# Two groups of nine and seven sequences in a mixture-of-experts kernel with linear attention

## The chip, the core and the metric

The kernel runs on one NeuronCore of a Trainium2 chip. Its engines are TensorE (PE), VectorE (DVE), ScalarE (ACT), GpSimd (POOL), which here issues indirect DMAs only, and SyncE (SP), which issues all other DMAs. Each engine works through its own program in order and waits for semaphores of the others. The metric is the device time of one execution in microseconds.

## The reference

x holds 16 sequences of 512 tokens of 128 elements. Each sequence is normalised, and linear attention and a mixture of experts are added to it:

```python
xn = layernorm(x)
# attention: 16 heads of 8, chunks of 32 tokens, causal
q, k, v = split(xn @ W_qkv.T)
q, k = (elu(q) + 1) * D ** -0.5, elu(k) + 1
num = causal prefix of k (x) v, times q ;  den = causal prefix of k, times q
attn = (num / max(den, 1e-6)) @ W_out.T
# experts: 32 experts, 4 for each token
t = rmsnorm(xn) * norm_scale
vals, idx = top_k(t @ gate_w.T + gate_b, 4);  w = softmax(vals)
h = swiglu(w1[e] @ t + b1[e])          # for each of a token's experts e
out = sum over e of w[e] * (w2[e] @ h + b2[e])
x + attn + out
```

## The kernel before

The work runs in four stages, each written out engine by engine, with an order made by hand.

*Routing* (lines 686 to 1128). `route` calls one `step` for each of the 16 sequences: gate, top 4, softmax, rank of each token within its expert, row number of each token in its expert's segment. It calls them for two groups of eight, and after each group calls `tables(g)`: the count of rows for each expert is summed by TensorE from `carry`, VectorE makes from it `padtab` (where zero rows go) and clears `carry`. After the second group VectorE also makes the tables `rowtab` and `wtab`, which say for each tile of 256 rows where its rows and its weights lie. GpSimd scatters the token rows (line 446), 16 indirect DMAs for each sequence, into `expert_rows` of the group. SP writes pads of zeros behind each expert's rows (line 270), those of group 0 between the spills of the second group, those of group 1 ahead of the first loads of attention.

*First attention* (five sequences, `EARLY`). `sequence` in the PE and DVE programs has eight parts (`prefix`, `outer`, `with_q`) per sequence. In position `p` the sequence worked on is `ORDER[p]`: 14, 15, 0, 1, 2 and so on.

*Expert tiles* (line 881 on TensorE). 192 tiles, 96 of each group. SP loads a tile's rows two bodies of four tiles ahead and stores its result. GpSimd waits for all stored tiles of a group, then gathers each sequence's 64 rows of results per partition in 16 indirect DMAs (line 466), in the order `GATHER_ORDER`: 0 to 7, 14, 15, 8 to 13. `BUFFERS` names the buffer that each one goes to. In the second half of the tiles VectorE adds the rows of sequences 0, 1 and 2 (`in_tiles`).

*Second attention* (positions 5 to 15). ScalarE weighs the gathered rows of a sequence (`weigh`, line 596) at places that `weighed_in` fixes: sequence 3 in position 5, 4 in 6, 5 in 7, sequences 14 and 6 in position 8, 7 in 9, 15 in 10, then 8, 9, 10, 11, 12 in positions 11 to 15. The first one of a position stands on ScalarE right behind `k_sums`, ahead of `q_features`, `repeat_reciprocals` (line 581) and `kv_features` (line 561). VectorE adds them one position later (`finish`), in the order `FINISH_ORDER`. The last sequence, 13, is not weighed: `last_rows` adds its 16 rows with their weights on VectorE (line 1219), at the very end.

```python
def weighed_in(p):
    return {EARLY: (3,), 8: (SEQS - 2, 6), 9: (7,), 10: (SEQS - 1,)}.get(
        p, () if p < EARLY else (p - 2,) if p < 8 else (p - 3,))
```

Of the kernel before, what the change touches and what calls it, by code (L numbers as in the profile page):

```python
# [24 lines left out]
P = 128  # L25
# [5 lines left out]
GSEQ = SEQS // GROUPS  # L31
FT = 256
SUB = FT // P
CAP = GSEQ * L
# [17 lines left out]
W_PART = NE * WROW // GSEQ  # L52
# [20 lines left out]
def build(nc, x, consts, params, gate_b, b2, weights, out):  # L73
    ds = bass.ds
    xs = [nc.dram_tensor(f"expert_rows{g}", [(NE + 1) * SEG, E], F32).ap() for g in range(GROUPS)]
    yd = [nc.dram_tensor(f"expert_out{g}", [NT * FT, E], F32).ap() for g in range(GROUPS)]
# [4 lines left out]
    with ExitStack() as ctx:  # L81
# [64 lines left out]
        carry = sb("carry", [P, NE], BF16)  # L146
# [79 lines left out]
        last_step = sem("last_step")  # L226
# [12 lines left out]
        LN_STEPS, TOP_STEPS, TAB_STEPS = 16, 11, 9  # L239
# [3 lines left out]
        GROUP_PARTS = GSEQ * SEQ_PARTS  # L243
        PADS = 8
        BODIES = NT // UNROLL
# [48 lines left out]
        def route(step, loop, tables, pause=lambda: None):  # L294


            for g in range(GROUPS):
                last = g == GROUPS - 1
                for u in range(SLOTS):
                    step(g, g * GSEQ + u, u, u, SLOTS)  # L300
                if g == 0:
                    pause()
                    for u in range(SLOTS):
                        step(g, SLOTS + u, u, u, SLOTS)
                with loop(g * GSEQ // 2 + (1 if g else 2), (g + 1) * GSEQ // 2 - last) as i:
                    for u in range(SLOTS):
                        step(g, i * 2 + u, u, SLOTS, SLOTS)
                if last:
                    for u in range(SLOTS):
                        step(g, SEQS - SLOTS + u, u, SLOTS, SLOTS - 1 - u)  # L310
                tables(g)
# [5 lines left out]
        def _(sp):  # L317
# [33 lines left out]
            with sp.Fori(0, GSEQ // 2) as i:  # L351
# [4 lines left out]
            sp.wait_ge(pads_ready, 1)  # L356
            with sp.Fori(GSEQ // 2, SEQS // 2 - 1) as i:
                for u in range(2):
                    store_xc(i * 2 + u, u)
                    pad(sp, mybir.EngineType.SP, 0, (i * 2 + (u - GSEQ)) * (NE // GSEQ), NE // GSEQ, pads_done[0])  # L360
            for j in range(GSEQ - 2, GSEQ):
                pad(sp, mybir.EngineType.SP, 0, j * (NE // GSEQ), NE // GSEQ, pads_done[0])
            sp.wait_ge(pads_ready, 2)
            for k in range(NE // PADS):
                pad(sp, mybir.EngineType.SP, 1, k * PADS, PADS, pads_done[1])
# [14 lines left out]
            for u in range(2):  # L380
                sp.wait_ge(spilled[u], 16 * (SEQS // 2))
                sp.wait_ge(q_spilled[u], 16 * (SEQS // 2))
            for p in range(SLOTS, EARLY + SLOTS):
                load_q(p)
                load_xn(p)

            def move(load, store):

                if load:
                    g, i = load  # L390
                    rows = table(rowtab[0:1, ds(i * UNROLL + g * NT, UNROLL)], mybir.EngineType.SP, NE * SEG)
                for q in range(UNROLL):
                    if load:
                        g, i = load
                        sp.wait_ge(ft_done, i * UNROLL + (g * NT + q + 1))
                        sp.dma_start(xin[q], xs[g][ds(rows[q], FT), :].rearrange("(p s) e -> p (s e)", p=P)
                                     ).then_inc(xs_loaded[q], 16)
                    if store:
                        g, i = store
                        sp.wait_ge(y_ready, ready(i * UNROLL + (g * NT + q)))  # L400
# [5 lines left out]
            for g in range(GROUPS):  # L406
                sp.wait_ge(dummy_done, 16 * GROUPS)
                sp.wait_ge(pads_done[g], 16 * NE)
                for u in range(2):
                    sp.wait_ge(scattered[g][u], 16 * TPS * TOPK * GSEQ // 2)  # L410
                sp.wait_ge(tabs_ready, 1)
                for i in range(LAG):
                    move((g, i), (g - 1, BODIES - LAG + i) if g else None)
                for i in range(BODIES - LAG):
                    move((g, i + LAG), (g, i))
            for i in range(BODIES - LAG, BODIES):
# [3 lines left out]
            for p in range(EARLY, SEQS):  # L420
# [3 lines left out]
                for j in finished_in(p):  # L424
                    store_fin(j)
            store_fin(FINISH_ORDER[-2])
            last = FINISH_ORDER[-1]
            for i, (t, count) in enumerate(((0, TPS - 1), (TPS - 1, 1))):
                sp.wait_ge(last_step, (i + 1) * TOPK)
                sp.dma_start(out_d[:, last * TPS + t:last * TPS + t + count, :],  # L430
                             xres[:, last * L + t * E:last * L + (t + count) * E].rearrange("p (t e) -> p t e", t=count)
                             ).then_inc(fin_stored, 16)
            sp.wait_ge(fin_stored, 16 * (SEQS + 1))
# [3 lines left out]
        def _(pool):  # L437

            for g in range(GROUPS):
                for j in range(GSEQ):  # L440
                    s = g * GSEQ + j
# [8 lines left out]
            for g in range(GROUPS):  # L450
                for u in range(2):
                    pool.wait_ge(scattered[g][u], 16 * TPS * TOPK * GSEQ // 2)
            for j, s in enumerate(GATHER_ORDER):
                if j % GSEQ == 0:
                    for q in range(UNROLL):
                        pool.wait_ge(y_stored[q], 16 * (BODIES * (j // GSEQ + 1) + 1))
# [7 lines left out]
                for c in range(TPS * TOPK):  # L464
                    n = s * TPS * TOPK + c
                    pool.indirect_dma_start(  # L466
                        out=yg[buf][:, c * E:(c + 1) * E], out_offset=None, in_=yd[s // GSEQ][:, :],
# [8 lines left out]
        def _(act):  # L476
# [65 lines left out]
            route(step, act.Fori, lambda g: None, second_part)  # L542
# [59 lines left out]
            for s in range(EARLY):  # L602
# [7 lines left out]
                if s == 0:  # L610
                    act.wait_ge(w_loaded, 16 * GSEQ)
# [56 lines left out]
            for s in range(EARLY, SEQS):  # L668
# [9 lines left out]
                for j in weighed_in(s)[1:]:  # L678
                    weigh(j)

# [696 lines left out]
```

## Time and profile before

| what | us |
|---|---|
| median of 3 runs (lowest, highest) | 748.55 (747.61, 753.09) |
| the profiled execution's own time | 752.27 |
| its span, first to last instruction | 750.2 |
| PE busy | 682.5 (91%) |
| DVE busy | 663.3 (88%) |
| ACT busy | 500.9 (67%) |
| POOL busy | 518.4 (69%) |
| mean granted clock of TensorE | 0.974 |

Busy time is the union of an engine's instructions; matmuls are pipelined, so it is no measure of peak. By the time of the first instruction of each stage, routing ends and attention begins near 150 us, the tiles begin near 240 us and the second attention near 544 us.

### The profile page before, as it was taken

Reading aid. Unit: us, or ns where it says so; the run is one execution under the profiler, and the core shown is the slowest. Engines: PE = TensorE matmul, PEld = TensorE weight load, DVE = VectorE, ACT = ScalarE, POOL = GpSimd, SP = SyncE. Lnnn points to the kernel's source line nnn. Section 1 sums busy time; section 2 is a strip of 40 time slices with the busy share of each in tenths; the row PEclk is TensorE's granted clock in tenths of the full one; section 3 lists DMA queues with packets and bytes.
Section 4 is the critical chain, followed back from the end, with each engine's and each line's share of the span. In section 5 each row is a group of like instructions: output and inputs, shape, how many; then the busy total and the mean of one; then the engine's idle time right before and its main releaser. Section 6 shows DMA issues by size and latency. Waiting matters only on the chain.

```text
span 750.2 us, 18978 instructions
## 1 busy us (share of the span) xinstructions
PE 682.5 (91%) x5350; PEld 589.0 (79%) x5350; DVE 663.3 (88%) x1841; ACT 500.9 (67%) x1355; POOL 518.4 (69%) x516
## 2 busy tenths in 40 slices
PE   0829989799998999999999999999799999999994
PEld 0516556489997899889899889999788988998893
DVE  5788899778787999999999999999668999999998
ACT  2638878435232989889989888989755575555550
POOL 0077777777777777777716777777777777777770
PEclk9968999999999999999999999999989999999998
DMA  7536666263223677677667777777632333333221
GB/s 243 186 115 219 224 247 233 101 244 131 76 80 100 199 226 225 203 228 225 212 191 215 220 214 223 228 221 222 185 110 74 92 93 106 104 107 102 65 66 48
DMA packets 101695, 123.82 MB, mean 165 GB/s; under 512 B 16992, under 2 KB 82912, under 8 KB 101600
## 3 DMA queue, kind: packets, MB, share of 16 engines
q1 hardware_dynamic: 85216, 89.09, 37.4%
q0 software_dynamic: 16384, 33.59, 14.8%
q8 instruction: 44, 0.72, 0.4%
q14 instruction: 51, 0.42, 0.2%
HBM read 60.48 MB, written 62.13 MB: 163 GB/s over the span
## 4 chain that ended last, share of the span: by engine, by line
PE 80%; DVE 11%; issue 5%; ACT 1%; DMA 1%; DVEq 1%; SPq 0%; ACTq 0%
PE bank L802 16%; PE ob L901 11%; PE kvb L891 11%; PE bank L894 11%; PE bank L884 6%; PE ob L819 5%; PE kvb L761 4%; PE bank L792 3%; PE bank L786 3%; PE bank L828 2%; PE ob L844 2%; PE ob L814 1%; DVE i L1051 1%; PE ob L836 1%; ACT xn L481 1%
## 5 line engine op out<-in xcount | busy, mean ns | idle before, releaser
L446 POOL DMA_INDIRECT expert_rows<-xr,sidx x256 | 259.6, 1014 | 118.5 <-issue 81.2
L466 POOL DMA_INDIRECT xr<-expert_out,gidx x128 | 126.7, 990 | 55.8 <-issue 38.4
L901 PEld LDWEIGHTS ob<-wslot,tiles_c 128*128 128x128 f32 x768 | 110.1, 190 | 17.7 <-DVE tiles_c L1299 4.8
L466 POOL DMA_INDIRECT W<-expert_out,gidx x96 | 100.1, 1043 | 29.3 <-issue 29.3
L901 PE MATMUL ob<-wslot,tiles_c 128*128 128x128 f32 x768 | 117.9, 276 | 0.5 <-DVE tiles_c L1299 0.5
L891 PE MATMUL kvb<-tiles_a,wslot 128*128 128x256 f32 x384 | 115.0, 381 | 0.7 <-issue 0.7
L894 PE MATMUL bank<-tiles_a,wslot 128*128 128x256 f32 x384 | 114.2, 379 | 0.0
L1288 DVE TENSOR_SCALAR tiles_b<-kvb,wslot 128x256 f32<-128x256 f32 x192 | 92.6, 482 | 16.1 <-PE kvb L891 15.2
L622 ACT ACTIVATE wslot<-W 128x386 f32 x192 | 100.0, 521 | 0.3 <-issue 0.3
L1291 DVE TENSOR_SCALAR tiles_c<-bank,wslot 128x256 f32<-128x256 f32 x192 | 92.7, 483 | 0.0
L628 ACT ACTIVATE tiles_a<-bank 128x256 f32<-128x256 f32 x192 | 73.1, 381 | 23.7 <-PE bank L894 17.8
L638 ACT ACTIVATE tiles_b<-tiles_b 128x256 f32<-128x256 f32 x192 | 79.9, 416 | 11.0 <-DVE tiles_b L1288 3.1
L894 PEld LDWEIGHTS bank<-tiles_a,wslot 128*128 128x128 f32 x384 | 73.0, 190 | 9.8
L1299 DVE SCALAR_TENSOR_TENSOR tiles_c<-tiles_c,tiles_b 128x256 f32<-128x256 f32 x192 | 80.5, 420 | 0.0
L643 ACT ACTIVATE yo<-ob 128x256 f32<-128x256 f32 x192 | 73.2, 381 | 2.6 <-PE ob L901 2.6
L884 PE MATMUL bank<-cst,xin 128*128 128x128 f32 x384 | 73.3, 273 | 1.4 <-DVE xres L1203 0.8
L802 PE MATMUL bank<-cst,xin 128*128 128x128 f32 x512 | 69.8, 280 | 2.3 <-DVE xin L1170 2.0
L802 PE MATMUL bank<-cst,tiles_c 128*128 128x128 f32 x512 | 68.6, 283 | 0.4 <-DVE tiles_c L1170 0.4
L802 PEld LDWEIGHTS bank<-cst,xin 128*128 128x128 f32 x512 | 63.2, 191 | 7.1 <-DVE xin L1170 5.4
L802 PEld LDWEIGHTS bank<-cst,tiles_c 128*128 128x128 f32 x512 | 62.7, 194 | 4.6 <-DVE tiles_c L1170 2.8
L891 PEld LDWEIGHTS kvb<-tiles_a,wslot 128*128 128x128 f32 x384 | 58.0, 191 | 1.3 <-issue 1.1
L884 PEld LDWEIGHTS bank<-cst,xin 128*128 128x128 f32 x384 | 48.4, 142 | 2.2 <-DVE xres L1203 1.0
(163 smaller groups left out, 1302.3 us busy)
## 6 DMA issues: line engine op xcount, KB each, us to landing
xin<-expert_rows SPq DMA_DIRECT2D x192, 128.0 KB
expert_out<-yo SPq DMA_DIRECT2D x192, 128.0 KB
expert_rows<-zeros SPq DMA_DIRECT2D x66, 128.0 KB, 1.8
spill<-xc SPq DMA_DIRECT2D x28, 256.0 KB, 2.3
xc<-spill SPq DMA_DIRECT2D x28, 256.0 KB, 3.1
W<-weights SPq DMA_DIRECT2D x8, 772.0 KB
expert_rows<-xr,sidx POOLq DMA_INDIRECT x256
out<-xres SPq DMA_DIRECT2D x15, 256.0 KB
```

The costliest lines, as they stand in the source:

```text
L446: pool.indirect_dma_start(out=xs[g][:, :], out_offset=bass.IndirectOffsetOnAxis(ap=sidx[:, n:n + 1], axis=0), in_=xr[:, s * L + t * E:s * ...
L466: pool.indirect_dma_start(out=yg[buf][:, c * E:(c + 1) * E], out_offset=None, in_=yd[s // GSEQ][:, :], in_offset=bass.IndirectOffsetOnAxis ...
L622: act.activation(wslot[q], W[:, ds(col, WROW)], ACT.Copy).then_inc(w_ready, 1)
L638: act.activation(silu[q % 2], glu[q % 2], ACT.Silu, scale=ALPHA).then_inc(silu_ready, 1)
L802: m = pe.matmul(AB[r % 2][:, e * P:(e + 1) * P], kv[r % KVS][:, e * P:(e + 1) * P], tri, start=True, stop=True)
L884: m = pe.transpose(XTB[q % 2][:, i * P:(i + 1) * P], xin[q][:, i * E:(i + 1) * E], ident)
L891: pe.matmul(GLB[q % 2][:, 0:FT], wslot[q][:, 0:FF], xT[q], start=True, stop=True).then_inc(g_done, 1)
L894: pe.matmul(LNB[q % 2][:, 0:FT], wslot[q][:, FF:2 * FF], xT[q], start=True, stop=True).then_inc(l_done, 1)
L901: m = pe.matmul(YB[q % 2][:, i * E:(i + 1) * E], hid[q % 2][:, i * P:(i + 1) * P], wslot[q][:, 2 * FF:2 * FF + E], start=True, stop=True)
L1288: TS(glu[u], GLB[u][:, 0:FT], wslot[q][:, WROW - 2:WROW - 1], LIMIT, ALU.add, ALU.min).then_inc(glu_ready, 1)
L1291: TS(lin[u], LNB[u][:, 0:FT], wslot[q][:, WROW - 1:WROW], LIMIT + 1.0, ALU.add, ALU.min).then_inc(lin_ready, 1)
L1299: STT(hid[u], lin[u], 1.0 - LIMIT, silu[u], ALU.max, ALU.mult).then_inc(h_ready, 1)
```

## The change

The groups become nine and seven sequences (0 to 8, 9 to 15), with 104 and 88 tiles. `carry` gets a column block for each group, so the routing goes through all sequences without a break, and the counts of both groups are made once, at its end. All pads are written by SP behind the spills, in batches between the loads of attention. The table operations become eleven steps, one in each part of the first sequences of attention, and TensorE turns the tables in the second one, into the bank `OB`. The rows of sequences 0, 1 and 2 are added within the tiles eight in eleven tiles rather than two in three, from the 20th tile after group 0. The last sequence's rows are weighed on ScalarE and added by TensorE into the bank in which the projection accumulates; VectorE then adds that bank once. `weighed_in`, `FINISH_ORDER` and `BUFFERS` stay.

```diff
-GSEQ = SEQS // GROUPS
+GSEQ = (9, 7)
+START = (0, GSEQ[0], SEQS)
-GATHER_ORDER = (*range(GSEQ), SEQS - 2, SEQS - 1, *range(GSEQ, SEQS - 2))
+GATHER_ORDER = (*range(GSEQ[0]), SEQS - 2, SEQS - 1, *range(GSEQ[0], SEQS - 2))
 FINISH_ORDER = (0, 1, 2, 3, 4, 5, SEQS - 2, 6, 7, SEQS - 1, *range(8, SEQS - 2))
-IN_TILES, AFTER = (0, 1, 2), 18
+IN_TILES, AFTER = (0, 1, 2), 19
+TABLES_IN = 1
 BUFFERS = (0, 1, 2, 3, 4, 0, 1, 2, *range(5, 11), 3, 4)
-NT = -(-((CAP * TOPK + NE * (FT - 1)) // FT) // UNROLL) * UNROLL
-TILES = GROUPS * NT
+NT = [-(-((n * L * TOPK + NE * (FT - 1)) // FT) // UNROLL) * UNROLL for n in GSEQ]
+FROM = (0, NT[0])
+TILES = sum(NT)
...
-        carry = sb("carry", [P, NE], BF16)
+        carry = sb("carry", [P, GROUPS, NE], BF16)
...
-            k, at = divmod(n - NT - AFTER, 3 * TPS * TOPK // 2)
-            return [(IN_TILES[k], 2 * (at // 3) + at % 3)] if 0 <= k < len(IN_TILES) and at % 3 < 2 else []
+            k, at = divmod(n - NT[0] - AFTER, 22)
+            return [(IN_TILES[k], 8 * (at // 11) + at % 11)] if 0 <= k < len(IN_TILES) and at % 11 < 8 else []
...
+            middle = GSEQ[0] // 2
+            for first, end in ((SLOTS, middle), (middle + 1, SEQS // 2 - 1)):
+                with loop(first, end) as i:
                     for u in range(SLOTS):
+                        step(0 if end == middle else 1, i * 2 + u, u, SLOTS, SLOTS)
+                if end == middle:
                     for u in range(SLOTS):
-                        step(g, SEQS - SLOTS + u, u, SLOTS, SLOTS - 1 - u)
-                tables(g)
+                        step(group(2 * middle + u), 2 * middle + u, u, SLOTS, SLOTS)
+            for u in range(SLOTS):
+                step(1, SEQS - SLOTS + u, u, SLOTS, SLOTS - 1 - u)
+            tables()
...
+            sp.wait_ge(pads_ready, 1)
+            pads(0, 1)
             for p in range(SLOTS, EARLY + SLOTS):
                 load_q(p)
                 load_xn(p)
+                if p < SLOTS + 3:
+                    pads(3 * (p - SLOTS) + 1, 3 if p < SLOTS + 2 else 1)
...
+            sp.wait_ge(fin_first, SEQS)
+            sp.dma_start(out_d[:, last * TPS:(last + 1) * TPS, :],
+                         cols(xres, last, L).rearrange("p (t e) -> p t e", t=TPS)).then_inc(fin_stored, 16)
             store_fin(FINISH_ORDER[-2])
...
             for j, s in enumerate(GATHER_ORDER):
-                if j % GSEQ == 0:
+                g = 0 if s < START[1] else 1
+                if j in START:
                     for q in range(UNROLL):
-                        pool.wait_ge(y_stored[q], 16 * (BODIES * (j // GSEQ + 1) + 1))
+                        pool.wait_ge(y_stored[q], 16 * (sum(BODIES[0:g + 1]) + 1))
...
+            for n in range(TPS * TOPK):
+                if n % TOPK == 0:
+                    act.wait_ge(last_loaded[n // TOPK], 16 * TOPK)
+                row = yg[gathered_in(last)[0]][:, n * E:(n + 1) * E]
+                i = act.activation(row, row, ACT.Copy, scale=wts[:, ds(last * (TPS * TOPK) + n, 1)])
+                if n % TOPK == TOPK - 1:
+                    i.then_inc(last_weighed, 1)
...
+            def tables():
+                pe.wait_ge(carry_ready, SEQS + 1)
+                pe.wait_ge(tr_done, SEQS + SLOTS)
+                pe.wait_ge(xnT_ready, SEQS + SLOTS)
+                pe.matmul(TABB[:, 0:GROUPS * NE], ones[:], carry[:].rearrange("p g n -> p (g n)"),
+                          start=True, stop=True).then_inc(cnt_done, 1)
                 for b in range(2):
                     project_kv(0, 0, b)
+
+            def turn_tables():
                 pe.wait_ge(tab_step, TAB_STEPS)
+                pe.wait_ge(fin_first, TABLES_IN)
                 for k in range(2 * GROUPS):
-                    m = pe.transpose(TABB[0:1, k * P:(k + 1) * P], tcol[:, 5 + k // GROUPS, k % GROUPS:k % GROUPS + 1], ident)
+                    m = pe.transpose(OB[0:1, k * P:(k + 1) * P], tcol[:, 5 + k // GROUPS, k % GROUPS:k % GROUPS + 1], ident)
                 m.then_inc(tabT_done, 1)
-                pe.wait_ge(tabs_ready, 1)
...
+                if s == TABLES_IN:
+                    pe.wait_ge(tabs_ready, 1)
...
+            def add_last_rows(s):
+                pe.wait_ge(rdT_ready, SEQS)
+                for n in range(TPS * TOPK):
+                    t, k = divmod(n, TOPK)
+                    if k == 0:
+                        pe.wait_ge(last_weighed, t + 1)
+                    pe.matmul(OB[:, t * P:(t + 1) * P], ident, yg[gathered_in(s)[0]][:, n * E:(n + 1) * E],
+                              start=(n == 0), stop=False, skip_group_check=True)
...
+                    if s * HALVES + r < TAB_STEPS:
+                        table_step(s * HALVES + r)
+                    if s == TABLES_IN and r == HALVES - 3:
+                        copy_tables()
...
             for k in range(SUMS):
+                if k == SUMS - 1:
+                    finish_first(SEQS - 1)
                 finish(FINISH_ORDER[-2], k)
-            finish_first(SEQS - 1)
-            last_rows(FINISH_ORDER[-1])
```

## Rows read from the trace of the kernel before

**Rows 1.** The page's busy times: us, share of the span, instructions.

```profile
PE 682.5 (91%) x5350; PEld 589.0 (79%) x5350; DVE 663.3 (88%) x1841; ACT 500.9 (67%) x1355; POOL 518.4 (69%) x516
```

**Rows 2.** Stretch: length, each engine's busy us, granted clock, DMA share, GB/s.

```profile
738.90:750.20 11.30, 1.16 (x8) 0.97 (x8) 8.79 (x22) 0.00 (x0) 0.00 (x0) 0.76 0.23 70
```

**Rows 3.** Timeline of POOL (start, us, operation, idle before): scatters, gathers.

```profile
377.50 0.98 POOL L446 DMA_INDIRECT expert_rows<-xr,sidx  x1 [0.30 <-issue]
395.51 0.97 POOL L466 DMA_INDIRECT xr<-expert_out,gidx  x1 [17.04 <-DMA expert_out<-yo]
...
600.70 1.25 POOL L466 DMA_INDIRECT W<-expert_out,gidx  x1 [0.30 <-issue]
...
730.91 0.94 POOL L466 DMA_INDIRECT routing<-expert_out,gidx  x1 [0.30 <-issue]
```

**Rows 4.** Timeline of ACT in position 8 of attention.

```profile
603.21 4.78 ACT L596 ACTIVATE W<-W,wts 128x128 f32<-128x128 f32 x16
...
609.64 0.63 ACT L581 ACTIVATE kcs<-dn 128x512 f32<-128x512 f32 x1 [0.47 <-DVE dn L1192]
```

**Rows 5.** Chain of waits in the routing (start, us, what): sequences 5, 7, 10.

```profile
72.80 0.29 DVE routing L1035
...
84.93 0.29 DVE routing L1035
...
106.18 0.29 DVE routing L1035
```

**Rows 6.** Timeline of all engines where attention begins.

```profile
145.23 0.18 PE L744 MATMUL bank<-carry,ones 128*128 128x32 bf16 x1
...
148.29 0.63 ACT L565 ACTIVATE oh<-oh 128x512 f32<-128x512 f32 x1
...
150.69 1.97 PE L786 MATMUL bank<-cst,tiles_b 128*128 128x128 f32 x8 [1.45 <-DVE wtab L1126]
```

**Rows 7.** Groups by line, 168.6 to 238 us: busy, mean ns, idle before.

```profile
L1158 DVE SCALAR_TENSOR_TENSOR tiles_b<-kvb,oh 128x512 f32<-128x512 f32 x3 | 2.1, 690 | 4.5 <-ACT oh L565 4.5
```

**Rows 8.** Timeline of SP's queue: pads, then the first tile's loads.

```profile
149.76 17.35 SPq L270 DMA_DIRECT2D expert_rows<-zeros  x26
...
236.14 8.22 SPq L396 DMA_DIRECT2D xin<-expert_rows  x9
```

**Rows 9.** Timeline of PE: the same matmul of tiles 88 and 96.

```profile
377.21 0.60 PE L891 MATMUL kvb<-tiles_a,wslot 128*128 128x256 f32 x2
...
389.44 0.60 PE L891 MATMUL kvb<-tiles_a,wslot 128*128 128x256 f32 x2
```

**Rows 10.** DMA issues: count, KB each, median us from issue to landing.

```profile
spill<-xc SPq DMA_DIRECT2D x28, 256.0 KB, 2.3
...
routing<-expert_out,gidx POOLq DMA_INDIRECT x32, 2.5
```

**Rows 11.** Timeline of PE in position 8: turned denominators, then next sums.

```profile
613.31 0.60 PE L836 MATMUL ob<-cst,kcs 128*128 128x128 f32 x4
...
615.53 1.16 PE L786 MATMUL bank<-cst,tiles_b 128*128 128x128 f32 x8
```

**Rows 12.** Timeline of DVE in position 8: next k features, next sm.

```profile
614.25 0.69 DVE L1158 SCALAR_TENSOR_TENSOR tiles_b<-kvb,oh 128x512 f32<-128x512 f32 x1 [1.01 <-ACT oh L565]
...
619.06 0.55 DVE L1256 TENSOR_TENSOR sm<-bank,cst 128x387 f32<-128x387 f32 x1
```

**Rows 13.** Stretches after the tiles, columns as in Rows 2.

```profile
544.30:549.00 4.70, 4.65 (x22) 4.68 (x23) 1.88 (x3) 0.41 (x1) 3.48 (x4) 0.50 0.67 207
549.00:551.40 2.40, 2.37 (x16) 2.18 (x15) 1.39 (x3) 1.75 (x7) 1.79 (x3) 0.76 0.24 71
```

**Rows 14.** Timeline of all engines at the end.

```profile
735.76 0.60 ACT L588 ACTIVATE rdT<-ob 128x512 f32<-128x512 f32 x1 [2.19 <-PE ob L836]
...
743.13 5.04 DVE L1219 SCALAR_TENSOR_TENSOR xres<-routing,wts,xres 128x128 f32<-128x128 f32 x16
```

**Rows 15.** Chain of waits at the end: the projection's matmuls.

```profile
709.29 0.89 PE ob L844 x8
```

More of the change, by code:

```diff
@@ L294, in route, with group @@
         def route(step, loop, tables, pause=lambda: None):
[L297 to L302, printed above, removed]
+            def group(s):
+                return 0 if s < GSEQ[0] else 1
+            for u in range(SLOTS):
+                step(0, u, u, u, SLOTS)
+            pause()
+            for u in range(SLOTS):
+                step(0, SLOTS + u, u, u, SLOTS)
+            middle = GSEQ[0] // 2
+            for first, end in ((SLOTS, middle), (middle + 1, SEQS // 2 - 1)):
+                with loop(first, end) as i:
                     for u in range(SLOTS):
[L304 to L305 removed]
+                        step(0 if end == middle else 1, i * 2 + u, u, SLOTS, SLOTS)
+                if end == middle:
                     for u in range(SLOTS):
[L307 to L311 removed]
+                        step(group(2 * middle + u), 2 * middle + u, u, SLOTS, SLOTS)
+            for u in range(SLOTS):
+                step(1, SEQS - SLOTS + u, u, SLOTS, SLOTS - 1 - u)
+            tables()
         block = ctx.enter_context(nc.Block())
@@ L355, in _, with pads @@
                     sp.dma_start(part, weights[:, ds(i * (2 * W_PART) + u * W_PART, W_PART)]).then_inc(w_loaded, 16)
-            sp.wait_ge(pads_ready, 1)
-            with sp.Fori(GSEQ // 2, SEQS // 2 - 1) as i:
+            with sp.Fori(W_PARTS // 2, SEQS // 2 - 1) as i:
                 for u in range(2):
                     store_xc(i * 2 + u, u)
[L360 to L365, printed above, removed]
+            def pads(first, count):
+                for n in range(first, first + count):
+                    g, k = divmod(n, NE // PADS)
+                    pad(sp, mybir.EngineType.SP, g, k * PADS, PADS, pads_done[g])
             def load_xn(p):
@@ L425, in _ @@
                     store_fin(j)
+            last = FINISH_ORDER[-1]
+            sp.wait_ge(fin_first, SEQS)
+            sp.dma_start(out_d[:, last * TPS:(last + 1) * TPS, :],
+                         cols(xres, last, L).rearrange("p (t e) -> p t e", t=TPS)).then_inc(fin_stored, 16)
             store_fin(FINISH_ORDER[-2])
[L427 to L433, printed above, removed]
+            sp.wait_ge(fin_stored, 16 * SEQS)
         @block.gpsimd
@@ L439, in _ @@
             for g in range(GROUPS):
-                for j in range(GSEQ):
-                    s = g * GSEQ + j
+                for j in range(GSEQ[g]):
+                    s = START[g] + j
                     pool.wait_ge(sidx_ready, s + 1)
@@ L679, in _ @@
                     weigh(j)
+            last = FINISH_ORDER[-1]
+            for n in range(TPS * TOPK):
[5 more added lines that the diff above has]
+                    i.then_inc(last_weighed, 1)
         @block.tensor
@@ L731, in step @@
                               start=False, stop=False, skip_group_check=True)
-                pe.wait_ge(carry_ready, s + (1 + g))
-                pe.matmul(R, ones[:], carry[:].unsqueeze(1).broadcast_to([P, TPS, NE]),
+                pe.wait_ge(carry_ready, 1 if isinstance(s, int) and s == START[g] else s + 1)
+                pe.matmul(R, ones[:], carry[:, g, :].unsqueeze(1).broadcast_to([P, TPS, NE]),
                           start=False, stop=True, skip_group_check=True).then_inc(rank_done, 1)
@@ L844, in project_out @@
                     m = pe.matmul(OB[:, t * P:(t + 1) * P], attT[:, t * P:(t + 1) * P], prm[:, P_OUT:P_OUT + E],
-                                  start=True, stop=True)
+                                  start=not rows_added, stop=True, skip_group_check=rows_added)
                 m.then_inc(o_done, 1)
@@ L1000, in ranks, with count @@
                    ALU.mult).then_inc(rank_read, 1)
-            def count(s):
+            def count(g, s):
                 dve.wait_ge(top_step, s * TOP_STEPS + TOP_STEPS)
-                TT(carry[:], carry[:], msum[:], ALU.add).then_inc(carry_ready, 1)
+                TT(carry[:, g, :], carry[:, g, :], msum[:], ALU.add).then_inc(carry_ready, 1)
             def rank(s, u):
@@ L1043, in choose @@
                 if before:
-                    count(s - 1)
+                    count(g - 1 if isinstance(s, int) and s == START[g] else g, s - 1)
                 dve.wait_ge(top_step, c + 2)
@@ L1128, in first_step, with copy_tables @@
+            def copy_tables():
+                dve.wait_ge(tabT_done, 1)
+                rows = OB[0:1, :].rearrange("p (k g j) -> p k g j", k=2, g=GROUPS)
+                for g in range(GROUPS):
+                    dve.tensor_copy(rowtab[0:1, FROM[g]:FROM[g] + NT[g]], rows[:, 0, g, 0:NT[g]])
+                    i = dve.tensor_copy(wtab[0:1, FROM[g]:FROM[g] + NT[g]], rows[:, 1, g, 0:NT[g]])
+                i.then_inc(tabs_ready, 1)
             def first_step(g, s, u, before, after):
```

155 lines of the change are left out of this document (71 added, 84 removed).

## Prediction

> **What bounds the kernel now.** I read the page's busy times first, then the table by stretch, then the chain of waits. TensorE (PE) is busy 91% of the span and ScalarE (ACT) 67% [rows 1]; after 738.9 us TensorE works only 1.16 us [rows 2]. So the last 11.3 us are not TensorE's, and in attention and the tiles whatever makes it wait adds to the time. Two queues run beside it. GpSimd (POOL) issues scatters and gathers almost without a break, some 20 us for each sequence, in program order [rows 3]. ScalarE does strictly what comes next in its program: weighing gathered rows (line 596) stands ahead of the copies that attention needs [rows 4].
>
> **Removing the break.** In the routing, the step of sequence 5 begins its line 1035 at 72.80, sequence 7 at 84.93, sequence 10 at 106.18 [rows 5]. An undisturbed step is (84.93 − 72.80)/2 = 6.06 us; the three steps over the break take 21.25 us. With no count, no copy and no cleared carry between sequences 7 and 8, three steps are 18.2: saved 3.1 us (from 2.0, if going from straight code back into a loop stays dear, to 4.2, if straight steps are quicker).
>
> **Tables into attention.** TensorE's count matmul starts at 145.23; the first sums of attention, at 150.69, wait for features that VectorE makes behind the tables [rows 6]. ACT's exponential ends at 148.29 + 0.63 = 148.92. Without the tables VectorE makes the features there and the sums start at about 149.7: saved 1.0 us. The work comes back. Eleven table steps of 0.15 to 0.35 us stand in VectorE's order in the first two sequences, four small copies in the second. From the third part on they fit: VectorE waits 1.5 us a sequence for ACT's exponential (4.5 us in three) [rows 7]. Early in a sequence TensorE follows VectorE closely, so I charge 0.5 us for the early steps and 0.4 us for the four transposes, 0.9 in all (from 0.3, all hidden, to 2.0, nearly all serial). The pads move behind the spills on SP's queue: 64 of them at the present pace (26 in 17.35 us, [rows 8]) end near 191 us, the tiles need them at 236; hidden. Their loads for the next sequences wait at most 16 us behind pads and stay ahead of use.
>
> So the tiles begin 3.1 + 1.0 − 0.9 = 3.2 us earlier. Call this shift D; it moves tiles, gathers and attention alike. The tile loop itself stays 192 tiles (104 + 88 for 96 + 96) and I cost it at nothing: the in-tile rows are as many, and the last scatter, issued at 377.50 whatever the routing does [rows 3], is now due 12 us later. With equal groups the tiles would come to need it about 3 us sooner.
>
> **Nine and seven.** This is where I expect the loss. The first gather waits for the last tile of group 0 to be stored; it starts at 395.51 [rows 3]. Eight tiles take 389.44 − 377.21 = 12.23 us [rows 9], so it starts 12.2 us later (less D). Also GATHER_ORDER puts all nine sequences of group 0 ahead of sequence 14, which becomes the tenth gathered, not the ninth. The tenth's last gather is issued at 600.70 now [rows 3]; a gather lands 2.5 us after its issue [rows 10], so 603.2. After: 603.2 + 12.2 + 0.3 (a little more of it in attention, where gathers are slower) = 615.7 − D. But weighed_in and FINISH_ORDER are unchanged: ACT weighs sequence 14 first thing in position 8 of attention, at 603.21 − D [rows 4]. It waits 12.5 us. Behind it on ACT stand the next q features, the repeated reciprocals, the next k features. Now the weighing starts at 603.21 and the reciprocals follow at 609.64, of which 0.5 us was idle [rows 4]; after, they start at about 622.1 and end at 622.7. TensorE's turn of the denominators, at 613.31, moves to 622.8 [rows 11]: 9.5 us late, all of it idle. The k features follow on ACT in 1.6 us, so VectorE's at 614.25 move to 624.3, 10.0 us late, and its chain to the next sm at 619.06 [rows 12] would be 10.0 late too, at 629.1.
>
> The clock adds to this. After the idle stretch at 540 us the granted clock is 0.50, the 1.2 GHz level, and is back to full only near 550, 5.8 us after work began at 544.3 [rows 13]. After 9.5 us of nothing I expect the same: the transposes, prefix, numerators of some 2.2 us between 613.31 and 615.53 [rows 11] take 4.2, and the sums' first part is slow too, so VectorE gets the sums at about 629.9 in place of 629.1. In all the stall costs 11 us (from 9.5, TensorE's lateness with no clock loss, to 14, half clock for 7 us with the chain behind it serial). The Trainium skill (TensorE: Matmul & The Clock Gate, What's actually happening) states that half rate is the resting state and that work lifts it; the rows at 540 to 550 agree, and by that page, as by the rows, the stall is 11 rather than 10.
>
> **The tail.** Now, after TensorE ends at 738.9, VectorE finishes sequence 12, adds attention's output, and adds 16 rows in 5.04 us from 743.13 to 748.17 [rows 14]; the last store follows and the span ends at 750.2. After, ACT is free at 735.76 + 0.60 = 736.4 [rows 14]; with the stall the gathers are in by then. It weighs 16 rows in 4.78 us, the price of line 596 [rows 4]: 741.2. TensorE adds them with 16 float32 matmuls; four such with their weights take 0.89 us (line 844, [rows 15]), so 3.6 us from 738.9: 742.5. The projection takes 0.9 (743.4), VectorE's add 0.7 (744.1), the last add of sequence 12 another 0.7 (744.8). Two stores of 256 KB follow; one such lands in 2.3 us [rows 10], the second queues behind the first: near 748.0. Saved 2.2 us (from 0.8, if TensorE drops to half clock, to 2.9).
>
> **Sum.** −3.2 + 11.0 − 2.2 = +5.6 us on the profiled span of 750.2. That execution took 752.27 us in all, 3.7 above the median of the runs shown; put on the median, 748.55 + 5.6 = 754.2 us, 0.7% more.
>
> **Rivals.** *Slower by over 1%.* The gathers ahead of sequence 14 run slower than I let them. It is decided where the stall passes 12.9 us, that is where ten sequences' gathers take 2 us more than the 207.7 us they take now from 395.51 to 603.2. The last sequences run at (730.91 − 600.70)/6 = 21.7 us each; those up to 600.70 at 205.2 us for 159 gathers, 20.6 for 16. At the slower pace for half of the ten the stall is 11 + 5.5 = 16.5 us and the time 759.7. For it: VectorE's attention work and GpSimd overlap more when gathers start later. Against: only 12 us of gathering move from tiles to attention, which at those paces is 0.6 us, and 0.3 of it I have counted. The Trainium skill (SBUF — State Buffer, SBUF: two separate sides) states that GpSimd and some VectorE forms share a port that one holds while the other waits, so descriptors can come late; the two paces above would bear that out, no run here separates it.
>
> *The wait is absorbed.* If ACT did not stop (gathers 12 us faster, or started earlier), the last gather would be the bound: landed at 733.4 + 12.2 = 745.6, then weighing of the last part 1.2, adds 0.9, projection 0.9, two adds 1.4, stores 3.2: 753.2, 3.0 later than now. Total −3.2 + 3.0, about 748.4. For it: ACT is idle a third of the time. Against: its order is fixed and the gathers' pace is steady.
>
> *Faster by over 1%.* It needs 7.5 us. With the break at 4.2, the tables at 1.0 for nothing, the tail at 2.9 and no stall, it is 8.1 us, 740.4. This wants both no wait for sequence 14 and gathers that end early; the 12.2 us of [rows 9] speak against both.
>
> **Chances.** Forecast (751 to 756) 0.50; slower rival, with whatever else makes the stall over 12.9, 0.33; absorbed (744 to 751) 0.11; faster 0.06. A change under about 1% can't be told from none in this kernel: faster 0.06, same 0.61, slower 0.33. For the range I leave out the faster case, a part of the absorbed one and the far end of the slower: 748 to 760.
>
> **What would show it.** Line 1035 at even steps of 6 us through sequences 7 to 10. The sums of attention some 4 us earlier at the first sequence, the first tile 3 us earlier. The first gather near 404.5. In position 8 of attention an ACT wait of about 12 us ahead of line 596's counterpart, released by a gather into W, TensorE idle beside it for 9.5 us and the clock at 0.50 after. A tail of about 9 us after the last numerators. If ACT shows no such wait, the forecast is wrong in its largest term; if the wait is there but TensorE does not idle, ACT had slack that I missed.

## The result, and the profile after

The changed kernel takes 756.76 us (median of 7 runs, 755.77 to 758.8) against 748.55 before; the medians lie 8.2 us apart. The ratio by the runs is 1.0095, with a 95% interval of 1.008 to 1.0111. The profiled execution took 757.83 us, its span 756.0.

Busy times have hardly moved against [rows 1]; the page's chain has. Busy times of the changed kernel (us, share, instructions), then its chain's shares by engine:

```profile
PE 687.1 (91%) x5381; PEld 593.3 (78%) x5381; DVE 657.1 (87%) x1823; ACT 506.0 (67%) x1371; POOL 522.1 (69%) x516
...
PE 53%; POOL 21%; issue 11%; DVE 11%; ACT 2%; DMA 1%; DVEq 1%; POOLq 0%; ACTq 0%; SPq 0%
```

The same line of the page of the kernel before:

```profile
PE 80%; DVE 11%; issue 5%; ACT 1%; DMA 1%; DVEq 1%; SPq 0%; ACTq 0%
```

A fifth of the span now hangs on GpSimd's issues (21% in a second profile of this kernel, 34% in a third). The chain of waits of the changed kernel (start, us, what), first in the routing, then where it leaves GpSimd, then at the end:

```profile
84.90 0.29 DVE routing L1068
...
102.50 0.29 DVE routing L1068
...
607.43 0.95 POOL W L474
609.93 2.50 DMA W<-expert_out,gidx
612.45 1.32 ACT W L604 x5
613.92 3.31 ACT W L604 x11
618.98 1.12 PE ob L855 x4
...
747.27 3.77 PE ob L865 x32
751.03 0.91 PE ob L873 x8
751.94 0.02 issue
751.97 0.69 DVE xres L1248
```

Sequences 7 and 10 now stand 17.60 us apart where [rows 5] have 21.25. In the middle the last gather of sequence 14 lands at 612.43, ScalarE weighs it, TensorE turns the denominators: that is the new wait. At the end TensorE adds the last rows. The timelines of the changed kernel give the places of [rows 6], [rows 3] and [rows 4]: first sums of attention, GpSimd, and ScalarE in position 8 of attention (start, us, operation, idle before):

```profile
146.16 1.02 PE L803 MATMUL bank<-cst,tiles_b 128*128 128x128 f32 x7 [2.51 <-issue]
...
379.43 0.95 POOL L453 DMA_INDIRECT expert_rows<-xr,sidx  x1 [0.30 <-issue]
403.30 1.22 POOL L474 DMA_INDIRECT xr<-expert_out,gidx  x1 [22.92 <-DMA expert_out<-yo]
609.93 0.94 POOL L474 DMA_INDIRECT W<-expert_out,gidx  x1 [0.30 <-issue]
...
596.77 0.88 ACT L582 ACTIVATE kcs<-bank,sm 128x128 f32<-128x128 f32 x3
612.45 4.78 ACT L604 ACTIVATE W<-W,wts 128x128 f32<-128x128 f32 x16 [14.80 <-DMA W<-expert_out,gidx]
...
618.32 0.61 ACT L589 ACTIVATE kcs<-dn 128x512 f32<-128x512 f32 x1
```

ScalarE is done with the k sums at 597.65 and waits 14.80 us; the reciprocals end at 618.93, where [rows 4] have 610.27. TensorE beside it, where [rows 11] have 613.31 and 615.53:

```profile
606.73 1.05 PE L819 MATMUL bank<-cst,xin 128*128 128x128 f32 x8
618.98 1.12 PE L855 MATMUL ob<-cst,kcs 128*128 128x128 f32 x4 [11.20 <-ACT kcs L589]
...
623.18 2.02 PE L803 MATMUL bank<-cst,tiles_b 128*128 128x128 f32 x8
```

Two stretches of the changed kernel (columns as in [rows 2]): behind the wait, and the tail.

```profile
747.27:756.00 8.73, 4.66 (x40) 4.47 (x40) 3.96 (x6) 2.17 (x8) 0.00 (x0) 0.93 0.30 90
611.37:625.02 13.65, 6.04 (x38) 5.40 (x39) 5.26 (x9) 12.54 (x38) 10.60 (x11) 0.50 0.19 54
```

The granted clock is 0.50 (1.2 GHz) for 13.65 us around the wait's end; the tail is 8.73 us where [rows 2] have 11.30.

Position by position (start of TensorE's sums, in us of each profile; the last three columns are of three profiles of the changed kernel):

| | before | first | second | third |
|---|---|---|---|---|
| sums of position 8 | 598.12 | 592.43 | 592.42 | 590.67 |
| weighing of sequence 14 starts | 603.21 | 612.45 | 611.19 | 610.73 |
| sums of position 10 | 634.48 | 642.89 | 640.93 | 640.02 |
| position 8 to 10 | 36.36 | 50.46 | 48.51 | 49.35 |
| span | 750.2 | 756.0 | 754.3 | 753.2 |

The changed kernel comes to position 8 earlier by 5.7 to 7.5 us, loses 12.2 to 14.1 there and ends later by 3.0 to 5.8. The column before is of one execution, 3.7 us above the median of its kernel, so the ends lie closer here than the medians do.

### The profile page after: what moved, and what is told of

Its sections match the earlier page's. It is cut to its first block, busy times and chain, and to the rows that moved or that the text cites. A ratio compares the mean times of both kernels' runs of the same rounds, so it can differ in the third digit from the quotient of the medians.

```text
span 756.0 us, 19024 instructions
## 1 busy us (share of the span) xinstructions
PE 687.1 (91%) x5381; PEld 593.3 (78%) x5381; DVE 657.1 (87%) x1823; ACT 506.0 (67%) x1371; POOL 522.1 (69%) x516
## 4 chain that ended last, share of the span: by engine, by line
PE 53%; POOL 21%; issue 11%; DVE 11%; ACT 2%; DMA 1%; DVEq 1%; POOLq 0%; ACTq 0%; SPq 0%
POOL xr L474 14%; PE bank L819 12%; PE ob L933 6%; PE kvb L923 6%; PE bank L926 6%; POOL W L474 4%; PE ob L836 4%; PE bank L916 3%; PE kvb L778 3%; PE bank L809 2%; POOL routing L474 2%; PE bank L803 2%; PE ob L873 2%; PE bank L845 1%; PE ob L831 1%
## 5 line engine op out<-in xcount | busy, mean ns | idle before, releaser
L453 POOL DMA_INDIRECT expert_rows<-xr,sidx x256 | 262.7, 1026 | 117.3 <-issue 79.6
L1323 DVE TENSOR_SCALAR tiles_b<-kvb,wslot 128x256 f32<-128x256 f32 x192 | 92.7, 483 | 14.8 <-PE kvb L923 14.1
```

Source lines behind the costliest of these rows:

```text
L453: pool.indirect_dma_start(out=xs[g][:, :], out_offset=bass.IndirectOffsetOnAxis(ap=sidx[:, n:n + 1], axis=0), in_=xr[:, s * L + t * E:s * ...
L1323: TS(glu[u], GLB[u][:, 0:FT], wslot[q][:, WROW - 2:WROW - 1], LIMIT, ALU.add, ALU.min).then_inc(glu_ready, 1)
```

## Experiments

Ratios are to the kernel before on the same chip, with 95% intervals. The theory: ScalarE's wait for sequence 14 costs what the routing saves and more, since gathers begin at the end of group 0's tiles. Its rivals: the gathers as such are slow, the groups need not be uneven, or the clock is the main cost.

**Gather sequence 14 ahead of sequence 8.** GpSimd then waits for both groups' tiles before the ninth gather.

```diff
-GATHER_ORDER = (*range(GSEQ[0]), SEQS - 2, SEQS - 1, *range(GSEQ[0], SEQS - 2))
+GATHER_ORDER = (*range(8), SEQS - 2, SEQS - 1, *range(8, SEQS - 2))
...
-                if j in START:
+                if j in (0, 8):
```

> The changed kernel with sequences 14 and 15 gathered ahead of sequence 8; nothing else. Theory (ScalarE waits for the gather of sequence 14, 14.8 us, and the stall costs about 14 us): sequence 14 is in 21 us earlier, the wait is gone, TensorE does not idle in position 8, attention ends near 733 us; but the last gather still ends near 741.5 us, so the tail becomes bound by it and the span is near 750 us: same as the kernel before, about 6 us under the changed one. Rival (late gathers slow attention as such, by traffic, and the order does not matter): the span stays near 756 us.

Measured: 752.39 us, 1.002 [1.001, 1.003]. ScalarE in position 8, and weighing the last sequence (timeline):

```profile
597.13 4.79 ACT L604 ACTIVATE W<-W,wts 128x128 f32<-128x128 f32 x16
...
736.68 1.28 ACT L693 ACTIVATE routing<-routing,wts 128x128 f32<-128x128 f32 x4 [3.78 <-DMA routing<-expert_out,gidx]
741.73 1.28 ACT L693 ACTIVATE routing<-routing,wts 128x128 f32<-128x128 f32 x4 [3.76 <-DMA routing<-expert_out,gidx]
```

Its chain of waits at the end, and the clock there:

```profile
739.28 2.42 DMA routing<-expert_out,gidx
...
743.05 2.08 PE ob L865 x8
745.13 1.72 PE ob L873 x8
```

```profile
738.40:744.90 6.50, 3.22 (x15) 2.92 (x15) 0.00 (x0) 1.28 (x4) 1.52 (x2) 0.50 0.11 30
```

The wait is gone: from the sums of position 8 to those of position 10 TensorE takes 36.38 us (592.04 to 628.42), as in the kernel before. About 0.75% goes with it, some 5.6 us of the 13, if ratios of different chips may be set side by side; the runs with transposes below give a smaller figure. The rest is taken by the next bound: the last gather lands at 741.70, TensorE has been waiting and works at clock 0.50, so the projection takes 1.72 us in place of 0.91. That is the rival "the wait is absorbed", now with its condition made true: nine and seven are bound by the gathers' end.

**Weigh sequence 14 later** (position 10, added after 7), the gathers as in the changed kernel.

```diff
-FINISH_ORDER = (0, 1, 2, 3, 4, 5, SEQS - 2, 6, 7, SEQS - 1, *range(8, SEQS - 2))
+FINISH_ORDER = (0, 1, 2, 3, 4, 5, 6, 7, SEQS - 2, SEQS - 1, *range(8, SEQS - 2))
...
-            return {EARLY: (3,), 8: (SEQS - 2, 6), 9: (7,), 10: (SEQS - 1,)}.get(
+            return {EARLY: (3,), 8: (6,), 9: (7,), 10: (SEQS - 2, SEQS - 1)}.get(
```

> The changed kernel with the gathers left as they are, but sequence 14 weighed in position 10 of attention, not 8, and finished behind 6 and 7. Theory: gathers come as late as in the changed kernel, yet ScalarE does not wait, so the stall of position 8 is gone as with the other order, and the last gather near 741.5 us bounds the end: near 750 us. Rival (what counts is when the gathers run, not which comes next on ScalarE): near 756 us.

Measured: 752.78 us, 1.0036 [1.0024, 1.0048]. No wait in position 8, and 34.83 us from its sums to those of position 10; ScalarE waits for the last sequence instead, 11.4 us in four waits, of which the last two (timeline) are:

```profile
739.07 1.28 ACT L693 ACTIVATE routing<-routing,wts 128x128 f32<-128x128 f32 x4 [3.39 <-DMA routing<-expert_out,gidx]
744.13 1.28 ACT L693 ACTIVATE routing<-routing,wts 128x128 f32<-128x128 f32 x4 [3.78 <-DMA routing<-expert_out,gidx]
```

A second way around the wait leads to the same bound. So the place of the weighing, not the pace of the gathers, made the stall.

**Groups of eight and eight**, all else of the change kept.

```diff
-GSEQ = (9, 7)
+GSEQ = (8, 8)
```

> The changed kernel with groups of eight and eight; routing without a break, tables within attention and the last rows on TensorE stay. Theory: the first gather starts about 12 us earlier than in the changed kernel, no wait for sequence 14 and no gather at the end; tiles begin near 237.4 us, but the scatters of group 1 end near 380.4 us as before and the first load of group 1 is due about 4 us sooner than in the kernel before, so TensorE stalls some 3 us (0 to 5) near tile 96. Span near 744 us, 0.7 to 1% under the kernel before. Rival (the uneven groups are needed: the scatters hold the tiles for longer): a stall near 385 us of 8 us and more, and a span of 749 us and more.

Measured: 750.89 us, 1.0005 [0.9993, 1.0016]. A stall of up to 5 us at the border of the groups was allowed for; it is more. The chain of waits of this kernel there:

```profile
382.68 2.48 DMA expert_rows<-xr,sidx
...
385.31 0.30 SPq L266
...
385.77 2.12 DMA xin<-expert_rows
```

TensorE's timeline there:

```profile
380.85 0.60 PE L923 MATMUL kvb<-tiles_a,wslot 128*128 128x256 f32 x2
387.94 0.69 PE L916 MATMUL bank<-cst,xin 128*128 128x128 f32 x2 [5.62 <-DMA xin<-expert_rows]
388.42 1.06 PE L923 MATMUL kvb<-tiles_a,wslot 128*128 128x256 f32 x2
```

SP's load of tile 96 waits for the last scatter, which lands at 385.16; TensorE waits 5.62 us, its clock is at 0.50 from 386.45 for 6.83 us, and the eight tiles up to tile 96 take 20.7 us, 8.5 more than the 12.23 of [rows 9]. The faster routing brings tiles forward (first tile 237.70) but not scatters, which GpSimd issues one after the other: the last one starts at 377.50 in [rows 3] and at 382.68 here. So even groups aren't free: in this profile they turn the 4 us won ahead of the tiles into 8.5 lost between them. That is one execution, the longest of the ten (753.00 us); in the twelve other profiles of this document the last scatter starts between 376.45 and 380.14, so the loss may be smaller as a rule. Why it came so late here stays open. The whole still comes out level with the kernel before, since the tail is saved and ScalarE waits for no gather. The rival "the groups need not be uneven" therefore stands: on the same chip even groups took 750.89 us, and nine and seven, with the wait removed either way, 752.39 and 752.78.

**TensorE kept at work during the wait.** First 90, then 118 transposes of the identity into the bank `OB`, which is written over afterwards, ahead of the wait for the denominators of position 8; they compute nothing that is used.

```diff
             def turn_denominators(s):
 
+                if s == 8:
+                    pe.wait_ge(fin_first, s)
+                    for n in range(90):
+                        pe.transpose(OB[:, 0:P], ident, ident)
                 pe.wait_ge(rep_ready, s + 1)
```

> The changed kernel with 90 extra transposes of the identity on TensorE, into a bank that is written over afterwards, put where TensorE waits 11.2 us in position 8: work that changes nothing but keeps TensorE busy for some 10 us of the wait. Theory (of the 14 us, 10 to 11 are the wait and 1 to 3 the half clock after it): granted clock 1.00 when the wait ends, the next sums 2 to 3 us earlier than at 623.2 us, span 1.5 to 3 us shorter than the changed kernel's 756.0. Rival (the chain through ScalarE and VectorE hides the slow clock): span the same as the changed kernel's.

Measured: 753.9 us, 1.0043 [1.0029, 1.0057], on a chip on which the changed kernel was not timed. The 90 transposes end 2.69 us before the wait does, and the clock falls after all. TensorE's timeline at the wait's end, and a stretch just behind it (columns as in [rows 2]):

```profile
618.34 0.66 PE L859 MATMUL ob<-cst,kcs 128*128 128x128 f32 x4 [2.69 <-ACT kcs L589]
```

```profile
619.70:623.20 3.50, 3.50 (x29) 2.86 (x28) 3.39 (x6) 3.50 (x13) 2.85 (x3) 0.51 0.23 61
```

So this kernel keeps the wait (16.11 us on ScalarE) and only shortens the half clock. It ran on the chip of the three kernels above, and that allows a comparison without the changed kernel: 752.39 with sequence 14 gathered early is 1.5 us less than 753.9, with intervals that just touch, and 752.78 with it weighed later is 1.1 us less, within them. The next runs had the changed kernel beside them.

> The changed kernel itself once more, beside the next run on the same chip. Both theories: a ratio of about 1.0095 (1.008 to 1.011) to the kernel before, TensorE at half its clock from about the weighing of sequence 14 for some 13 us (13.65 us in the profile taken first).

> Adds 118 transposes of the identity into a spare PSUM bank ahead of the wait for position 8's denominators; they compute nothing that is used and fill about 13 us of TensorE's idle stretch, so that it is busy to within a microsecond of the wait's end. Theory (the clock is a term of its own): the granted clock is full when the wait ends, and the run is 1 to 3 us (0.15 to 0.4%) faster than the changed kernel beside it, ratio to before about 1.006 to 1.008. Rival (the landing of the gathers and the chain of ScalarE and VectorE behind them hide the slow clock): no difference to the changed kernel, ratio 1.008 to 1.011.

Measured: changed kernel 756.29 us, 1.01 [1.0076, 1.0125]; with 118 transposes 755.41, 1.0089 [1.0065, 1.0112]. TensorE's timeline with 118 transposes:

```profile
605.17 13.04 PE L853 MATMUL ob<-cst 128*128 128x128 f32 x118
618.05 0.60 PE L859 MATMUL ob<-cst,kcs 128*128 128x128 f32 x4
```

and the same matmul of the changed kernel in the run beside it:

```profile
617.73 1.12 PE L855 MATMUL ob<-cst,kcs 128*128 128x128 f32 x4 [9.96 <-ACT kcs L589]
```

> The changed kernel a third time, on the same chip as the next run, since the kernel with 90 transposes (ratio 1.0043) was never timed beside it and the kernel with 118 came out at 1.0089 beside 1.0100. Both theories: ratio about 1.0095 to 1.010.

> The kernel with 90 transposes of the identity once more; they compute nothing that is used. Theory (the clock is worth what the rows between the weighing of sequence 14 and the sums of sequence 10 give, 0.6 to 1.3 us): 0.1 to 0.2% under the changed kernel beside it, ratio about 1.008 to 1.009. Rival (the 1.0043 of the first time was the dummies' own gain, some 4 us): 0.5% under the changed kernel beside it.

Measured: changed kernel 756.14 us, 1.0088 [1.0067, 1.011]; with 90 transposes 755.66, 1.0068 [1.0046, 1.009]. So the 1.0043 did not come back beside the changed kernel, and the gain of some 4 us that it suggested falls. The intervals of each pair overlap: 0.9 and 0.5 us are not told from nothing. Only the 118 transposes test the clock: with 90, TensorE idles 3.88 us at the end of the wait in the second profile, the clock is at 0.50 for 3.41 us from 622.25, and the four transposes of the denominators take 1.12 us as in the changed kernel. The profiles give a size. From the start of the weighing to the sums of position 10 the changed kernel takes 30.44, 29.74 and 29.29 us, the kernel with 118 transposes, at full clock, 29.13: 0.2 to 1.3 us. The two profiles with 90 take 29.22 and 29.20. Full clock makes the four transposes 0.60 us in place of 1.12, but ScalarE's weighing and VectorE's chain set most of the way.

**The tail alone**, in the kernel before: the last rows weighed on ScalarE, added by TensorE, routing and groups as they were.

```diff
...
+            def add_last_rows(s):
+                pe.wait_ge(rdT_ready, SEQS)
+                for n in range(TPS * TOPK):
+                    t, k = divmod(n, TOPK)
+                    if k == 0:
+                        pe.wait_ge(last_weighed, t + 1)
+                    pe.matmul(OB[:, t * P:(t + 1) * P], ident, yg[gathered_in(s)[0]][:, n * E:(n + 1) * E],
+                              start=(n == 0), stop=False, skip_group_check=True)
...
-            project_out(SEQS - 1, 1)
+            add_last_rows(FINISH_ORDER[-1])
+            project_out(SEQS - 1, 1, rows_added=True)
...
```

> The kernel before with the change's tail alone: the last sequence's rows weighed on ScalarE, added by TensorE into the projection's bank, added once by VectorE. Theory (the change's tail saves 2.2 to 2.6 us, the rest of the kernel is untouched by it): from the end of the last numerators to the end of the span 8.7 us, not 11.3; span near 747.7 us, ratio to the kernel before near 0.9967. Rival (TensorE comes to the adds at half clock, or two whole stores end later than the one small one): no gain, ratio 1.00.

Measured: 748.03 us against 750.27 beside it, 0.9968 [0.9951, 0.9985]. The end of its chain of waits is that of the changed kernel, 10 us earlier:

```profile
737.13 3.77 PE ob L852 x32
740.90 0.91 PE ob L860 x8
...
741.83 0.69 DVE xres L1220
```

So the tail is worth its 2.2 us by itself. This kernel also shows where even groups stood: its tiles 88 to 96 take 12.98 us and its chain of waits runs back through the last scatter (from 378.27), without any gain of the routing.

**A tail of our own.** TensorE adds the first quarter of the last rows, projects, then adds the rest, the last quarter in a bank of its own, so that VectorE and SP take three quarters while TensorE works on the last.

```diff
...
+                add(0)
+                pe.wait_ge(attT_ready, s + 1)
+                for t in range(TPS):
+                    pe.matmul(place(t), attT[:, t * P:(t + 1) * P], prm[:, P_OUT:P_OUT + E],
+                              start=(t == TPS - 1), stop=(t == 0), skip_group_check=True)
+                for t in range(1, TPS):
+                    m = add(t)
+                    if t >= TPS - 2:
+                        m.then_inc(o_done, 1)
...
```

> The kernel before with that tail drawn out further: TensorE adds the first quarter of the rows, projects, adds the other quarters as they are weighed, the last quarter in a bank of its own, so that VectorE adds and SP stores three quarters while the last is still on TensorE. Theory (each step behind the last matmul is on the path: the add of sequence 12 and the 256 KB stores): about 2 us less than the change's tail, span near 746 us, ratio near 0.994. Rival (the stores' fixed time sets the end): as the change's tail, 0.997.

Measured: 747.4 us, 0.9959 [0.9944, 0.9974]. The end of its chain of waits:

```profile
738.01 1.09 PE ob L866 x8
739.10 0.67 PE ob L874 x6
739.77 0.22 PE bank L874 x2
739.99 1.79 PE ob L866 x16
741.78 0.91 PE bank L866 x8
...
742.71 0.29 DVE xres L1363
```

The last add of VectorE is 0.29 us in place of 0.69. The step over the plain tail is under what was expected and within the intervals, but this version is faster than both the kernel before and the changed one.

**Sequence 14 gathered early, and this tail.** Nine and seven with the first experiment's gather order and the tail above.

```diff
-GATHER_ORDER = (*range(GSEQ[0]), SEQS - 2, SEQS - 1, *range(GSEQ[0], SEQS - 2))
+GATHER_ORDER = (*range(8), SEQS - 2, SEQS - 1, *range(8, SEQS - 2))
...
-            add_last_rows(FINISH_ORDER[-1])
-            project_out(SEQS - 1, 1, rows_added=True)
+            project_last(SEQS - 1, FINISH_ORDER[-1])
...
```

> The changed kernel with sequences 14 and 15 gathered ahead of sequence 8, and the tail as in tail_split. Theory (with the stall gone the last gather, landed near 742 us, is the bound, and behind it only a quarter's weighing, adds, one add and one 64 KB store are left, 5 to 6 us): span near 747.5 us, some 3 us under the 750.9 of the same order with the change's tail. Rival (attention is the bound, not the gather): as with the change's tail, near 751 us.

Measured: 751.7 us, 1.0016 [1.0001, 1.0031]. Its chain at the end:

```profile
738.10 2.49 DMA routing<-expert_out,gidx
...
741.94 2.09 PE bank L879 x8
...
744.05 0.29 DVE xres L1395
```

The last gather lands at 740.59 and TensorE adds the last quarter at half the clock, 2.09 us in place of 0.91. Some 3 us less than with the change's tail was expected; by the ratios of two chips, 1.0016 and 1.002, it is nothing that can be told. A better tail is worth little behind a late gather.

## Why the prediction was right or wrong

The forecast was 754.2 us, a change under 1%; measured were 756.76 and +0.95%, whose interval of 0.8 to 1.11% leaves out no change and reaches past that 1%. The profiled spans differ by 5.8 where the sum said 5.6, but two of its terms were too small, and they nearly cancel: −5.69 + 14.1 − 2.57 = +5.84 stands for −3.2 + 11.0 − 2.2. They cancel for a reason: a gather's landing ends the wait, so an earlier arrival lengthens it. That the total fits the spans to 0.2 us is luck all the same. The profile before is of an execution 3.7 us above its median, that of the changed kernel of one 1.1 above; the medians differ by 8.2. So most of the 2.6 us between 754.2 and 756.76 lie in the step that took the times from that profile and then put the sum on the lower median.

*Break.* Right in kind, a little small: three steps take 17.60 us, so 3.65 saved where 3.1 was put. The straight steps are quicker (5.9 us) and the way back into a loop costs nothing that is seen.

*Tables.* The first sums are at 146.16, 4.5 us earlier than in [rows 6]; less the 3.65, the tables gave 0.9 where 1.0 was put. The first tile is 4.04 earlier (237.41 against 241.45), so their work in attention costs 0.5, not 0.9. Tenths of a microsecond aren't certain here: the first sums are at 144.11 and 144.40 in two more profiles of the changed kernel, and at 147.83 and 149.32 in two with the old routing. Pads and tile loop at nothing: right, as far as the rows tell, since the first sums of the second attention are 4.45 earlier (539.90 against 544.35).

*The shift.* Put at 3.2, it is 4.45 by there and 5.69 by position 8. In this pair the last 1.24 goes with the clock: behind the tiles it was at 0.50 for 6.83 us in the profile before and for 3.41 in the first profile of the changed kernel. It doesn't make the shift smaller, though. The two other profiles of the changed kernel have 6.83 us there too and come to the second attention 5.68 and 7.10 earlier than the profile before (538.67 and 537.25), and the two kernels above with the old routing and a new tail come to position 8 at 596.44 and 597.22, where the profile before has 598.12. By these the shift at position 8 is some 4 to 7.5 us, more than 3.2 in each pair; where the part beyond the break and the tables comes from is not shown.

*The stall.* This is the term that failed in size. The mechanism was right in its place, releaser and order: ScalarE waits ahead of line 596's counterpart for a gather into W, the denominators come late, TensorE idles. When the gather lands was right to 0.1 us: 615.7 − 3.2 = 612.5, and the weighing starts at 612.45, though by two misses that cancel, since the first gather starts at 403.30 where 404.5 was put and the ten sequences take 1.1 us longer. What failed is the step that let ScalarE come there at 603.21 − 3.2 = 600.0: it came at 597.65. So the wait is 14.80 and not 12.5, TensorE idles 11.20 and not 9.5. A smaller slip works the other way: the forecast start of the reciprocals, 622.1, carried along the 0.47 us of idle that [rows 4] show ahead of them, and behind the wait it is gone (618.32 is 5.87 us after the weighing's start; in [rows 4] it is 6.43). The landing doesn't move with attention's own gains; whatever attention wins ahead of the wait, it loses in it. The kernels that take the wait away show that it was the cause of the loss in position 8, and that it is worth less than its length at the end, where the last gather is the next bound. How much less stays open: 0.6 to 0.75% of the 0.95 by ratios from different chips, but 1.1 and 1.5 us against the kernel with 90 transposes on the same chip, and that one isn't told from the changed kernel.

*The clock.* At 0.50 behind the wait, as foreseen; the work between the turned denominators and the next sums takes 4.20 us (618.98 to 623.18) where 4.2 was put. Its price on the end was put at 1 us, and the profiles say 0.2 to 1.3, which no timing here tells from none. The Trainium skill (TensorE: Matmul & The Clock Gate, What's actually happening) states that half rate is the resting state and that work lifts it. The rows of line 859 behind 118 transposes and of line 855 agree: 0.60 us behind 13.04 us of transposes, 1.12 behind an idle stretch.

*The tail.* Right; 2.57 us where 2.2 was put. TensorE's adds take 3.77 us (3.6 put), and ScalarE weighs from 744.67 to 749.44 and stays ahead of them.

*Rivals.* The slower one had its threshold at a stall of 12.9 us, from gathers that slow down. The stall passed it in two of three profiles (14.1, 12.2 and 13.0). From the first issue to the landing the ten sequences take 209.1, 209.2 and 210.6 us in these profiles, against 207.7, so gathers ran slower by 2 us in the third alone. The longest stall comes with gathers 1.4 us slower and ScalarE's early arrival; what slows the gathers, and the shared port that the prediction names, is not shown. The absorbed one, put at 748.4, comes true when the gather order is changed, at 752.39: the landing at 741.70 was foreseen as 745.6 − 3.2 = 742.4, but from there to the end are 9.2 us, not 7.6, for TensorE is at half its clock. Its span of 750.9 is thus 0.9 over the 750.0 of that sum; the other 3 us come, as in the forecast itself, from the median. The faster one is refuted as it was argued: without the wait the gathers end too late. One sentence on the unchanged tile loop was far too mild: equal groups would need the last scatter "about 3 us sooner", and cost 8.5 in the execution profiled.

## What to carry to other kernels

A stall is the difference of two arrivals, and both have to be forecast: work that comes to a wait earlier gains nothing if what it waits for is paced by another queue. Before one stage is made shorter, look at which queue runs through from start to end beside it (here GpSimd's scatters and gathers) and where it hands over; uneven groups ease one hand-over and delay the other. When an order written by hand says what comes next on an engine, change it along with the order in which its data arrive, and try each part alone: of this change only the tail was worth keeping.

## What the runs showed of the hardware that was not expected

The pace of indirect DMAs did not follow the routing that feeds them: the last scatter starts at 377.50, 379.43 and 382.68 us in the profiles before, after and with even groups, though the routing's last line 1035 (or 1068) comes 3.4 to 3.5 us earlier in the last two. In two more profiles of the changed kernel it starts at 376.58 and 377.37, so executions of one kernel differ by 3 us. How long the granted clock stays at 0.50 at one place differs between executions of the same kernel (around the wait 13.65 us in one profile of the changed kernel and 10.24 in two others), so a microsecond between two profiles can be the clock's alone. And the same kernel with 90 transposes stood 0.43% above the kernel before on one chip and 0.68% on another. The intervals (0.14% and 0.22% either way) overlap, so the chips aren't shown to differ; but a few tenths of a per cent are safely compared only between kernels that ran on the same chip.
